# Output bias added on VectorE beside the y pieces, and weighted sums issued two periods behind their exponentials

**Trace summary.** The page is one execution under the profiler, slowest core; times in us unless marked ns, Lnnn a source line. Parts: engine busy times, 40 slices in busy tenths (PEclk is TensorE's granted clock), DMA queues, the critical chain, the costliest instruction groups (busy, mean ns, idle before and its releaser), DMA issues. The chain is left out here.

```text
span 569.1 us, 14507 instructions
## 1 busy us (share of the span) xinstructions
PE 515.4 (91%) x5868; PEld 182.5 (32%) x5868; DVE 269.5 (47%) x692; ACT 505.5 (89%) x592; POOL 155.8 (27%) x175
## 2 busy tenths in 40 slices
PE   3489876999999999999999999999999999999993
PEld 1123212223333333323333333323333333334331
DVE  4893786453232333365434334365434435554452
ACT  2487945889999999999999999999999999999992
POOL 2200136777774000003000000003000067777050
PEclk9788967999999999999999999999999999999997
DMA  6289225317227204106450515106500022223020
GB/s 153 58 252 285 70 69 36 65 48 184 71 54 92 33 20 81 29 20 115 103 100 20 88 30 80 30 1 96 138 21 29 21 62 77 75 79 85 10 53 27
DMA packets 97959, 42.10 MB, mean 74 GB/s; under 512 B 57057, under 2 KB 93665, under 8 KB 97889
## 3 DMA queue, kind: packets, MB, share of 16 engines
q1 hardware_dynamic: 92976, 32.53, 26.6%
q0 software_dynamic: 4096, 8.40, 5.6%
q10 hardware_dynamic: 816, 0.21, 0.2%
HBM read 15.88 MB, written 16.84 MB: 57 GB/s over the span
## 5 line engine op out<-in xcount | busy, mean ns | idle before, releaser
L523 ACT ACTIVATE probs<-ps 128x1024 f32<-128x1024 f32 x512 | 484.1, 1039 | 30.8 <-PE ps L980 28.8
L995 PE MATMUL ps<-probs,v_sb 128*32 128x512 f32 x2048 | 276.3, 612 | 7.7 <-DVE o_turned L699 6.1
L980 PE MATMUL ps<-queries,keys 32*128 32x512 f32 x1024 | 132.1, 505 | 17.3 <-DVE keys L595 5.1
L980 PEld LDWEIGHTS ps<-queries,keys 32*128 32x128 f32 x1024 | 50.0, 185 | 189.0 <-ACT probs L523 152.3
L491 POOL DMA_INDIRECT xs<-results_dram,info x64 | 61.3, 958 | 105.3 <-DMA results_dram<-results 68.9
L711 DVE SCALAR_TENSOR_TENSOR gated<-tanh_sb,ps 128x256 f32<-128x256 f32 x72 | 30.3, 421 | 115.0 <-ACT tanh_sb L532 110.9
L478 POOL DMA_INDIRECT slots_dram<-xs,slot_idx x64 | 64.1, 1002 | 19.4 <-issue 19.4
L995 PEld LDWEIGHTS ps<-probs,v_sb 128*32 128x32 f32 x2048 | 47.6, 109 | 62.4 <-issue 39.0
L464 POOL TENSOR_TENSOR q_sq<-q_rows 128x1024 bf16<-128x1024 f32 x4 | 8.1, 2026 | 215.5 <-DVE q_rows L767 201.2
L1002 PE MATMUL ps<-turned,routed_w 128*32 128x256 f32 x640 | 42.2, 381 | 0.2 <-DVE turned L739 0.2
L699 DVE STREAM_TRANSPOSE o_turned<-ps 128x512 f32<-128x512 f32 x32 | 22.9, 716 | 37.8 <-PE ps L995 37.7
(11 more groups left out here) (137 smaller groups left out, 298.5 us busy)
## 6 DMA issues: line engine op xcount, KB each, us to landing
slots_dram<-zeros SPq DMA_DIRECT2D x1, 5120.0 KB, 18.5
results_dram<-results SPq DMA_DIRECT2D x40, 128.0 KB, 1.8
xs<-slots_dram SPq DMA_DIRECT2D x28, 160.0 KB, 4.4
queries<-q_high SPq DMA_DIRECT2D x30, 128.0 KB, 2.6
queries<-q_low SPq DMA_DIRECT2D x30, 128.0 KB, 2.6
base<-x SPq DMA_DIRECT2D x64, 32.0 KB, 1.8
out<-out_sb SPq DMA_DIRECT2D x32, 64.0 KB
xs<-x SPq DMA_DIRECT2D x3, 512.0 KB, 5.5
```

The lines of the kernel that those rows point to most:

```text
L523: nc.scalar.activation(probs[:, to:to + 2, :], ps[:, s:s + 2, :], ACT.Exp, bias=-SHIFT).then_inc(exp_done, 1)
L980: last = nc.tensor.matmul(ps[:, (4 * u + g) % SCORE_BANKS, :], keys[rows, b % 2, c * P:(c + 1) * P], queries[rows, pair % 8, half * BANK:( ...
L995: last = nc.tensor.matmul(ps[32 * g:32 * g + 32, O_BANK, :], v_sb[:, b * TILES + c, :], probs[:, (4 * q + g) % RING, :], start=c == 0, sto ...
```

**Timings so far.**

- median of 3 runs: 571.13 us
- the profiled execution's own time: 570.83 us
- its span in the trace: 569.1 us
- TensorE busy: 515.4 us (91%)
- ScalarE busy: 505.5 us (89%), of which L523 (exponentials) 484.1 us, L532 (tanh) 29.3 us
- VectorE / GpSimd busy: 269.5 us (47%) / 155.8 us (27%)
- ScalarE busy in 20 to 110 us: 64.5 of 90 us, so 25.5 us idle
- ScalarE busy in 110 to 500 us: 379.2 of 390 us, so 10.8 us idle
- granted TensorE clock, mean: 0.966 of full speed; 0.74 to 0.91 in the stretches from 20 to 110 us, 1.00 from 110 to 545 us
- `normalise` of three batches, L576, VectorE: 24 instructions in one block, from 34.69 us for 6.24 us

**Computes.**

```python
def reference(x, Wq, bq, Wkv, bkv, Wo, bo, gate_w, we_gate, we_up, we_down, ws_gate, ws_up, ws_down):
    # x: 4 batches x 1024 tokens x 128, f32
    xn = layernorm(x)
    # attention: 16 heads of 8, one shared key head and one shared value head
    q = (xn @ Wq.T + bq) * 8 ** -0.5
    k, v = split(xn @ Wkv.T + bkv)
    attn = softmax(q_by_head @ k.T) @ v
    attn_out = attn @ Wo.T + bo
    # feed-forward: top 2 of 8 experts (capacity 1280), plus 2 shared experts
    comb = top2_weights(softmax(xn @ gate_w.T))
    y = sum_e comb[:, e] * ((silu(xn @ we_gate[e].T) * (xn @ we_up[e].T)) @ we_down[e].T)
    sh = (silu(xn @ ws_gate.T) * (xn @ ws_up.T)) @ ws_down.T
    return x + attn_out + y + sh
```

**Patch.** Four things change. `weigh` runs two periods behind (`LAG = 2`) instead of one, and `take_output` and the half periods that are kept free of side work move by one period with it; the ring of 14 chunks stays. The bias add leaves GpSimd; VectorE adds it to a quarter of a batch (128x256) ahead of each of the 16 y pieces. The three `normalise` calls are six half periods apart instead of one. The rank task may start one half period later.

```diff
 SCORE_BANKS = 6
+LAG = 2
 RING = 14
...
-RANKED_FROM = 41
+RANKED_FROM = 42
...
-        ends_step = t % 2 == 0 and t // 2 % GROUPS_A_STEP == 0
+        ends_step = t % (2 * GROUPS_A_STEP) == 2 * (LAG - 1)
...
-                    ready = 2 * ((pair + 1) * HALVES * GROUPS_A_STEP + 1) + 2
+                    ready = 2 * ((pair + 1) * HALVES * GROUPS_A_STEP + LAG) + 2
...
-PERIODS = max(MAIN + 1, SLOTS_AT // 2 + 1)
+PERIODS = max(MAIN + LAG, SLOTS_AT // 2 + 1)
...
-            pool.wait_ge(late_weights_in, 5 * 16)
-            for b in range(BATCHES):
-                pool.wait_ge(base_in[b], 16 * 16)
-                nc.gpsimd.tensor_tensor(base[:, b * 8:(b + 1) * 8, :], base[:, b * 8:(b + 1) * 8, :],
-                                        bo_row[:, :].unsqueeze(1).to_broadcast([P, 8, EMBED]), ALU.add).then_inc(bias_added, 1)
             pool.wait_ge(slots_ready, 1)
...
                 elif kind == "y":
                     _, b, c, k = task
+                    to = base[:, b * 8:(b + 1) * 8, :].rearrange("p (a c) e -> p c a e", c=2)[:, c, 2 * k:2 * k + 2]
+                    dve.wait_ge(late_weights_in, 5 * 16)
+                    dve.wait_ge(base_in[b], 16 * 16)
+                    step(nc.vector.tensor_tensor(to, to, bo_row[:, :].unsqueeze(1).to_broadcast([P, 2, EMBED]), ALU.add))
                     dve.wait_ge(side_written, use + 1)
-                    dve.wait_ge(bias_added, b + 1)
-                    to = base[:, b * 8:(b + 1) * 8, :].rearrange("p (a c) e -> p c a e", c=2)[:, c, 2 * k:2 * k + 2]
...
                 for b in range(1, BATCHES):
                     normalise(b, range(TILES))
-                    yield
+                    for _ in range(6):
+                        yield
...
-                    if h == 0 and u and u % GROUPS_A_STEP == 0:
+                    if h == 0 and u >= GROUPS_A_STEP and u % GROUPS_A_STEP == LAG - 1:
                         take_output(u // GROUPS_A_STEP - 1)
...
-                    for _ in range(0 if t % (2 * GROUPS_A_STEP) == 0 else 2):
+                    for _ in range(0 if t % (2 * GROUPS_A_STEP) == 2 * (LAG - 1) else 2):
...
-                if 0 < u <= MAIN:
-                    weigh(u - 1)
+                if LAG <= u < MAIN + LAG:
+                    weigh(u - LAG)
```

More of the change, by code:

```diff
@@ L271, in program @@
         base_in = [sem(f"base_in{b}") for b in range(BATCHES)]
-        bias_added = sem("bias_added")
         first_tokens_in, tokens_turned = sem("first_tokens_in"), sem("tokens_turned")
```

**Forecast.** ScalarE's exponentials, 0.93 us apart, were taken to set the pace. The sum was 571.1 + 25 (lag stalls) + 0.4 (last weighted sum) - 9 (gains before 110 us) = 587 us; it predicted 586 us, range 568 to 602.

**Effect.** New time over old: 1.0123, so slower.

The changed kernel took 577.75 us (median of four runs, 577.65 to 578.58) beside 570.93 us for the kernel before in the same sessions: a ratio of 1.0123, with a 95% interval of 1.0105 to 1.0140. It is slower by 6.8 us by the medians, 7.0 us by the ratio; the forecast was 586 us.

A forecast was written before the change was run, and what follows sets the result against it.

The forecast's parts named there:

- That the lag takes no wait away: Later weighted sum on TensorE: removes no wait, since scores issued just ahead already waited for exponential 2u, later than the 2u-1 needed.
- That a period without side work has no slack left: Ring of 14: weighted sum ends at 555.25, the exponential needing it starts at about 555.3, without side work.
- The cost of the lag, +25.4 us with the tail: ScalarE stalls on the ring: +32 us, of which 7 replace idle time, so +25 us, plus 0.4 us at the end.
- the count of the stalls: ScalarE stalls from side work ahead of the weighted sum: about 190 pieces, 60 stalls of 0.35 us and 110 of 0.1 us.
- The last weighted sum: End of the kernel: it ends perhaps 0.4 us later.
- The gains before 110 us, -9 us: Before 110 us: -6 us from waits behind bias adds and 3 us more from spreading the normalising.
- Moving the bias: Before 110 us: VectorE stands about 2 us beside each bias add; removing the 6.03 us idle and its like gives -6 us.
- Spreading the normalising: Before 110 us: spreading 6.24 us of normalising gives 3 us more.
- That the sixteen new adds come while VectorE waits: VectorE: the 16 new adds come while it waits; no cost entered in the sum.
- The mechanism of the bias: Beside each bias add VectorE stands still about 2 us (2.48 us for two tiny instructions); the idle 6.03 us at 95.41 follows.
- The strongest other way: Side pieces fall mostly behind the weighted sum, nearly free; ring costs 2 us, gains stand: 564 us; chance of faster 0.17.

**Why the prediction had the direction right and the size wrong.**

**The main cause of the outcome.** The kernel became 6.8 us slower because the weighted sum now runs two periods behind while the ring that holds the exponentials stayed at 14 chunks. The change is a loss of some 22 us (21.8, with the spread of the runs 18 to 26) and a gain of some 15 us (14.8, 10.8 to 18.9). With the lag set back to one period and all else kept, the kernel took 554.9 us instead of 577.75. With lag 2 and a ring of 18 chunks it took 562.25 us: 16.0 us of the 21.8 are the ring. And the kernel before, with nothing changed but a ring of 10 instead of 14, became 14.3 us slower, and its exponentials waited for the weighted sum in the same way.

**That the lag takes no wait away: borne out.** The prediction read from the semaphores that the scores issued just ahead of the weighted sum already wait for a later exponential than the sum needs. With a ring long enough, lag 2 was still not faster than lag 1 (562.25 against 554.9 us). Put into the kernel before by itself, lag 2 cost 13.7 us, about what the ring of 10 cost there with lag 1.

**That a period without side work has no slack left: borne out.** In the changed kernel 51 exponentials waited for the weighted sum by 0.15 us or more, 21.1 us in all; in the kernel before none did. From 110 to 545 us the exponential that needs a weighted sum started 0.13 us behind its end in all 56 periods with side work just ahead of the sum, and 0.14 us behind it (median) in the other 152. In the kernel before it never started less than 1.4 us behind it.

**The cost of the lag, +25.4 us with the tail: near what was measured, 21.8 us (some 18 to 26), but put together wrongly.** The step that failed here is the count of the stalls. The prediction had 60 stalls of 0.35 us at the first piece of a chain and 110 of 0.1 us at the pieces that follow. From 110 to 545 us there were 41 of the first kind, of 0.33 us each (13.6 us), and 51 in the whole span. Most of the second kind did not occur: in that stretch 20 exponentials had an idle of 0.05 to 0.15 us before them, 2.3 us in all, and in the kernel before one had. The prediction also had no term for the overlap that is lost: a waiting exponential costs about 0.09 us more (1.02 us alone, 0.93 us in a row), which made 6.0 us of busy time. And about 6 us of the 21.8 are not the ring's; what they are was not settled. The last weighted sum, for which 0.4 us were put in, cost nothing: from the end of the last exponential to the end of the span it is 10.8 us after and 11.0 us before.

**The gains before 110 us, -9 us: the term that was mis-sized beyond the spread of the runs; they measured 14.8 us (10.8 to 18.9).** Moving the bias alone brought 7.9 us (4.6 to 11.2) where 6 were put in, which the spread allows. ScalarE's idle 4.49 us ahead of 75.5 us shrank to 2.40 us, besides the 6.03 us at 95.4 us that shrank to 2.19 us. Spreading the normalising alone brought 5.4 us (3.8 to 7.2) where 3 were put in. The idle 3.23 us at 44.9 us went, as forecast, and in the same run the later 6.03 us shrank to 3.86 us though the bias adds were still on GpSimd; the prediction had no term for such later waits. The two errors point the same way, 3.6 us too much loss and 5.8 us too little gain: together 9.4 us, the distance between the +16.4 us of the sum, which makes 587.5 us (put down as 587), and the +7.0 us that loss and gain make as measured. The stated 586 us is 1.5 us below that sum, without a reason given.

**That the sixteen new adds come while VectorE waits: not everywhere.** With the lag set back, one of them, of 0.41 us, lay at 81.18 us in VectorE's row of work while TensorE stood 2.02 us for the instruction behind it.

**The mechanism of the bias: borne out.** Two VectorE instructions on 128x32 elements took 2.48 us beside a GpSimd add that started 0.03 us earlier and took 2.34 us; with the bias moved and the lag at one, the same pair took 0.32 us. Beside each of the four adds of the kernel before lies one such VectorE row, of 1.98 to 2.52 us. The pair with the bias moved:

```profile
80.30 0.32 DVE L683 TENSOR_TENSOR pack<-route_col,slot 128x32 f32<-128x32 f32 x2
```

The Trainium skill, page "SBUF — State Buffer", section "Who interferes with whom", says that VectorE and GpSimd share a pair of ports under an exclusive lock, that a VectorE instruction with two inputs in SBUF contends with a GpSimd instruction that reads SBUF, and that the order of issue decides who blocks. By that rule such a VectorE instruction stands still until the bias add ahead of it is done, and this trace agrees: the pair ended 2.48 us after it began, 0.17 us behind the end of the add.

**The strongest other way**, that side pieces fall mostly behind the weighted sum where they are nearly free, at 564 us, did not come about: from 110 to 545 us 41 exponentials still stalled for the weighted sum, and with the ring as it was the lag cost some 22 us, not 2.

**What to carry to other kernels.**

When a consumer is moved further behind its producer, lengthen the ring between them by as much (here that gave back 16.0 of 21.8 us), and first see whether the move takes any wait away: here it took none, and with the longer ring it was still no faster. The slack is found by writing the wait of the producer as "needs consumer k", and asking in which period k is now issued and behind which other wait. A change that bundles several edits should be timed edit by edit: here the move of the bias and the spread of the normalising were worth some 15 us together, and the lag cost some 22. Small instructions that take as long as a neighbour's large one, on an engine that is only half busy, are worth following to the next wait behind them.

**What the runs showed that was not expected.**

- A short wait of ScalarE cost more than its idle time. The changed kernel has 6.0 us more busy time on ScalarE for the same 592 instructions, which idle gaps break 153 times instead of 85, and its idle time grew by only 1.0 us. An exponential alone shows 1.02 us, one in a row 0.93 us. The Trainium skill, page "ScalarE: Activation LUTs", section "What ACT_TABLE_LOAD costs", states that back-to-back activations overlap by about 93 ns. By that rule each break in the row costs 0.09 us beside the wait, and this trace agrees.
- The spread of one kernel's runs differed between variants of the same program: 553.9 to 559.4 us with the lag set back, against 561.8 to 563.5 us with lag 2 and the long ring.
- Closing a gap of ScalarE of 3.2 us at 45 us was worth 5.4 us (3.8 to 7.2). TensorE's granted clock from 23 to 60 us rose with it, from 0.83 to 0.89 of full speed, but that does not explain it: the kernel before with a ring of 10 also shows 0.89 there, with the normalising in one block, and the changed kernel, with the normalising spread, shows 0.85.
- A shorter ring and a longer lag cost the same. The kernel before took 585.05 us with a ring of 10 at lag 1, and 584.43 us with a ring of 14 at lag 2. From the 101st to the 501st exponential those two took 415.9 and 416.7 us, the changed kernel 416.9 us, and the kernel before 400.7 us.
